# Attention with two heads side by side in TensorE's rows, masks added by matmul, and both score pairs of a unit issued first

## The edit

Keys and queries are kept as two f32r parts in place of three bf16 parts. Three slots of 16 rows make 48 rows a head; the even and the odd head of a pair stand in partitions 0 to 63 and 64 to 127, the rows between being the maxima and padding. Tiles for the maxima are issued in pairs, one of each row half; narrow diagonal tiles are put together until they fill 512 columns; the causal mask is added in PSUM by bf16 matmuls of `pick` and `mask`, and VectorE reduces each tile plainly. In a unit both score pairs come first, then (in units with two score pairs) one pair of tiles, then the values, then the remaining pairs of tiles. The values are stored 32 columns a head in place of 17.

```diff
-VW = DK + 1
+VW = 2 * DK
 PARTS = 3
-SLOTS = 6
+SLOTS = 3
 SR = SLOTS * DK
+HALF = 64
...
-                    sp.wait_ge(part3, 4 * j + m + 1)
-                    sp.dma_start(S["qk"][m // 2, j, :, m % 2].rearrange("a p n -> p a n"), qkp[:, m])\
-                        .then_inc(qk_st[m], 16)
+                    sp.wait_ge(rest1, 4 * j + m + 1)
+                    sp.dma_start(S["qkr"][m // 2, :, m % 2, :, bass.ds(CH * j, CH)]
+                                 .rearrange("a p n -> p a n"), qk2[:, m].bitcast(F32)).then_inc(qk_st[m], 16)
...
             def cut_qk(j):
-                def rest_of(m):
+                for m in range(4):
                     dve.wait_ge(part1, 4 * j + m + 1)
-                    nc.vector.tensor_tensor(rest[:, m, :], ps_p[:, m % 2, :], qkp[:, m, 0, :],
+                    nc.vector.tensor_tensor(qk2[:, m, 1, :], ps_p[:, m % 2, :], qk2[:, m, 0, :].bitcast(F32),
                                             ALU.subtract).then_inc(rest1, 1)
-                rest_of(0)
-                for m in range(4):
-                    dve.wait_ge(rest1, 4 * j + m + 1)
-                    nc.vector.tensor_copy(qkp[:, m, 1, :], rest[:, m, :]).then_inc(part2, 1)
-                    if m < 3:
-                        rest_of(m + 1)
-                    dve.wait_ge(part2, 4 * j + m + 1)
-                    nc.vector.tensor_tensor(qkp[:, m, 2, :], rest[:, m, :], qkp[:, m, 1, :],
-                                            ALU.subtract).then_inc(part3, 1)
...
-    A_WIDTH = {(qb, kc): CH if qb // 4 > kc else P * (qb % 4 + 1) for qb in range(8) for kc in range(qb // 4 + 1)}
-    by_width = {w: [(*tile, hh) for tile, width in A_WIDTH.items() if width == w * P for hh in range(HG)]
-                for w in (1, 2, 3, 4)}
-    A_SLOTS = [[by_width[w].pop() for w in ((1, 4, 3, 4, 4) if c0 == 0 else (2, 4, c0 // P))]
-               for _, _, c0 in B_UNITS]
-    A_TILES = [tile for slot in A_SLOTS for tile in slot]
-    A_FIRST = [sum(len(slot) for slot in A_SLOTS[:u]) for u in range(UNITS)]
+    FULL = [("full", qb, j) for qb in range(4, 8) for j in range(2)]
+    WIDE = [("diag", qb, j) for qb in (3, 7, 2, 6) for j in range(2)]
+    BOTH = [("diag", 1, None), ("diag", 5, None), ("diag", 0, None)]
+    KINDS = {"f": FULL, "w": WIDE, "b": BOTH}
+    A_SLOTS = [[KINDS[kind].pop() for kind in kinds]
+               for kinds in ("fw", "f", "f", "b", "fw", "fw", "fw", "fw", "fw", "ww", "b", "b")]
+    A_TILES = [(*slot, e) for slots in A_SLOTS for slot in slots for e in range(2)]
+    A_FIRST = [2 * sum(len(slots) for slots in A_SLOTS[:u]) for u in range(UNITS)]
...
-    Q_PART = [0, 0, 0, 1, 1, 2]
-    K_PART = [0, 1, 2, 0, 1, 0]
+    Q_PART = [0, 0, 1]
+    K_PART = [0, 1, 0]
     NB = 4
-    LOADS = 2 * SLOTS + 1
+    LOADS = 4 * SLOTS + 1
     NP = 4
     LAG = 2
     NA = 3
...
-        qst = [sb(f"q{n}", [P, 2, HG, CH], BF16) for n in range(NB)]
-        kst = [sb(f"k{n}", [P, 2, HG, CH], BF16) for n in range(NB)]
+        qst = [sb(f"q{n}", [P, 2, SEQ], F32R) for n in range(NB)]
+        kst = [sb(f"k{n}", [P, 2, SEQ], F32R) for n in range(NB)]
         vst = [sb(f"v{n}", [P, 2, TT, HG, VW]) for n in range(NB)]
         prob = [sb(f"prob{n}", [P, HG, CH]) for n in range(NP)]
         osb = sb("osb", [P, 2, CH])
-        mask = sb("mask", [P, CH])
+        pick = sb("pick", [P, 2, P], BF16)
+        mask = sb("mask", [P, 2, 4, HALF], BF16)
...
+        def before(t):
+            return t - NA if t >= NA else max(x for x in range(len(A_TILES)) if x % NA == t) - len(A_TILES)
...
                 for st, w, part in ((qst[k], 0, Q_PART), (kst[k], 1, K_PART)):
                     for slot in range(SLOTS):
-                        src = S["qk"][w, bass.ds(2 * b, 2), part[slot], k // 2,
-                                      64 * (k % 2):64 * (k % 2) + 64, :]
-                        sp.dma_start(st[DK * slot:DK * slot + DK].rearrange("d c h n -> d c (h n)"),
-                                     src.rearrange("c (d h) n -> d c (h n)", h=HG)).then_inc(loaded[k], 16)
+                        for e in range(2):
+                            row = HALF * e + DK * slot
+                            first = HALF * (k % 2) + 32 * e
+                            src = S["qkr"][w, part[slot], k // 2, first:first + 32, bass.ds(SEQ * b, SEQ)]
+                            sp.dma_start(st[row:row + DK].bitcast(F32), src.rearrange("(d j) n -> d j n", j=2))                                .then_inc(loaded[k], 16)
                 sp.dma_start(vst[k][:].rearrange("p c t h d -> p c (t h d)"),
                              S["v"][bass.ds(2 * b, 2), k].rearrange("c p n -> p c n")).then_inc(loaded[k], 16)
             def max_rows(k, at):
                 sp.wait_ge(s_read, at + 3)
-                for part in range(PARTS):
-                    sp.dma_start(qst[k][SR + part:SR + part + 1],
-                                 mrow[HG * part:HG * part + HG, :].rearrange("h (c n) -> h c n", c=2))\
-                        .then_inc(rows_in[k], 16)
+                for e in range(2):
+                    row = HALF * e + SR
+                    sp.dma_start(qst[k][row:row + PARTS].bitcast(F32).rearrange("a j n -> a (j n)"),
+                                 mrow[2 * PARTS * e:2 * PARTS * e + 2 * PARTS, :]).then_inc(rows_in[k], 16)
...
                     nc.scalar.activation(prob[u % NP][:, heads[0]:heads[-1] + 1, c0:]
-                                         .rearrange("p (a b) n -> p a b n", a=2),
+                                         .rearrange("p (j e) n -> p e j n", e=2),
                                          ps_s[:, pair_bank(k, at), :, 0:per * (CH - c0)]
-                                         .rearrange("p a (b n) -> p a b n", b=per), ACT.Exp, scale=DK ** -0.5)\
+                                         .rearrange("p e (j n) -> p e j n", j=per), ACT.Exp, scale=DK ** -0.5)\
...
-                for t, (qb, kc, hh) in enumerate(A_TILES):
-                    w = A_WIDTH[qb, kc]
-                    dst = mx[:, k % 2, max_slot(qb, kc), hh:hh + 1]
-                    src = ps_a[:, t % NA, 0:w]
-                    ready = len(A_TILES) * n + t + 1
-                    if qb // 4 == kc:
-                        wait_alone(dve, passed, a_ready, ready)
-                        nc.vector.tensor_tensor_reduce(src, src, mask[:, CH - w:], 1.0, NEG,
-                                                       ALU.add, ALU.max, dst).then_inc(a_read, 1)
+                for t, (kind, qb, j, e) in enumerate(A_TILES):
+                    bank = ps_a[:, t % NA]
+                    dve.wait_ge(a_ready, len(A_TILES) * n + t + 1)
+                    if kind == "full":
+                        dst, src = mx[:, k % 2, qb + 4, 2 * e + j:2 * e + j + 1], bank
+                    elif j is not None:
+                        dst, src = mx[:, k % 2, qb, 2 * e + j:2 * e + j + 1], bank[:, 0:a_width(qb)]
+                    elif qb:
+                        dst, src = mx[:, k % 2, qb, 2 * e:2 * e + 2], bank.rearrange("p (j n) -> p j n", j=2)
                     else:
-                        dve.wait_ge(a_ready, ready)
-                        nc.vector.tensor_reduce(dst, src, AX_X, ALU.max).then_inc(a_read, 1)
+                        dst = mx[:, k % 2, 0:8:4, 2 * e:2 * e + 2]
+                        src = bank.rearrange("p (q j n) -> p q j n", q=2, j=2)
+                    nc.vector.tensor_reduce(dst, src, AX_X, ALU.max).then_inc(a_read, 1)
...
-            def a_tile(n, k, t):
-                qb, kc, hh = A_TILES[t]
-                w = A_WIDTH[qb, kc]
-                if not (isinstance(n, int) and n == 0 and t < NA):
-                    pe.wait_ge(a_read, len(A_TILES) * n + t - NA + 1)
-                nc.tensor.matmul(ps_a[:, t % NA, 0:w],
-                                 qst[k][0:SR, qb // 4, hh, P * (qb % 4):P * (qb % 4) + P],
-                                 kst[k][0:SR, kc, hh, 0:w], start=True, stop=True).then_inc(a_ready, 1)
+            def a_pair(n, k, t):
+                kind, qb, j, _ = A_TILES[t]
+                banks = [ps_a[:, x % NA] for x in (t, t + 1)]
+                wide = a_width(qb)
+                if kind == "full":
+                    parts = [(qb, j, 0, 0, CH)]
+                elif j is not None:
+                    parts = [(qb, j, 0, qb // 4, wide)]
+                elif qb:
+                    parts = [(qb, i, wide * i, qb // 4, wide) for i in range(2)]
+                else:
+                    parts = [(q, i, P * (q // 2 + i), q // 4, P) for q in (0, 4) for i in range(2)]
+                last = [None, None]
+                for x, (q, i, at, kc, w) in enumerate(parts):
+                    for e in range(2):
+                        if x == 0 and not (isinstance(n, int) and n == 0 and t + e < NA):
+                            pe.wait_ge(a_read, len(A_TILES) * n + before(t + e) + 1)
+                        rows = slice(HALF * e, HALF * e + SR)
```

(159 more changed lines are left out.)

## The computation

```python
t = pixel_unshuffle(x)                       # (16, 1024 tokens, 256)
h = layernorm(gelu(t @ w1 + b1) @ w2 + b2) * gamma + beta        # 256 -> 1024 -> 256
n = layernorm(h)
q, k, v = (n @ W.T for W in (q_heads, k_heads, v_heads))         # 16 heads of 16
s = where(causal, q @ k.T / 4, -inf)                             # per head, 1024 x 1024
h = h + softmax(s) @ v @ output_proj.T
n = layernorm(h)
h = h + down(fake_quant(silu(gate(fake_quant(n))) * up(fake_quant(n))))   # 256 -> 704 -> 256
```

## Where the time went without the edit

| | before |
|---|---|
| median of 3 runs | 3812.98 us (3808.52 to 3818.34) |
| profiled execution | 3812.77 us, span 3810.5 us |
| TensorE busy | 3519.2 us, 92% |
| VectorE busy | 3247.0 us, 85% |
| ScalarE busy | 2066.8 us, 54% |
| GpSimd busy | 1345.2 us, 35% |
| mean granted clock | 0.975 |
| HBM traffic | 95 GB/s over the span |

### One profiled run, no edit

How to read it: one execution, slowest core, us unless ns; L and a number is a source line. 1 busy time by engine, 2 the same in 40 slices (tenths; PEclk the granted TensorE clock), 3 DMA queues, 4 the chain that set the end, 5 groups by cost and what they waited for, 6 DMA issues and landing times. The chain is left out here.

```text
span 3810.5 us, 84541 instructions
## 1 busy us (share of the span) xinstructions
PE 3519.2 (92%) x23080; PEld 1963.3 (52%) x23080; DVE 3247.0 (85%) x8290; ACT 2066.8 (54%) x2694; POOL 1345.2 (35%) x1750
## 2 busy tenths in 40 slices
PE   8999999999958999999999999999999899687998
PEld 7888888888842333333333333333333588232444
DVE  7888888887858889888888888888988598797998
ACT  2332223322213667667666676666766422686876
POOL 3444444444441222222222222222122244564777
PEclk9999999999977999999999999999999999899999
DMA  2222222222245445455455554545543587000333
GB/s 90 100 87 84 96 100 100 100 80 91 96 112 94 80 76 94 83 86 91 78 93 83 87 90 78 91 84 84 93 76 60 174 285 255 6 0 12 110 110 121
DMA packets 202633, 363.12 MB, mean 95 GB/s; under 512 B 22912, under 2 KB 123008, under 8 KB 202240
## 3 DMA queue, kind: packets, MB, share of 16 engines
q1 hardware_dynamic: 202496, 361.79, 41.0%
HBM read 208.08 MB, written 152.04 MB: 95 GB/s over the span
## 5 line engine op out<-in xcount | busy, mean ns | idle before, releaser
L724 ACT ACTIVATE p_prob<-p_ps_s 128x1024 f32<-128x1024 f32 (+2 forms) x1280 | 1145.5, 936 | 543.8 <-PE p_ps_s L868 542.7
L782 DVE CUSTOM_DVE_ANT_0 p_ps_a<-p_ps_a,p_mask 128x128 f32<-128x128 f32 (+3 forms) x2048 | 975.6, 511 | 179.8 <-PE p_ps_a L845 165.4
L845 PE MATMUL p_ps_a<-p_k,p_q 96*128 96x512 bf16 (+3 forms) x3072 | 888.9, 336 | 74.6 <-DVE p_mx L782 44.6
L689 POOL TENSOR_SCALAR_AFFINE_SELECT p_prob<-p_prob 128x512 f32<-128x512 f32 x512 | 324.9, 635 | 1399.5 <-ACT p_prob L724 1399.1
L845 PEld LDWEIGHTS p_ps_a<-p_k,p_q 96*128 96x128 bf16 x3072 | 292.0, 97 | 868.3 <-DVE p_mx L782 600.0
L868 PE MATMUL p_ps_s<-p_q,p_k 99*128 99x512 bf16 (+3 forms) x3072 | 708.4, 328 | 16.3 <-ACT p_mrow L713 5.7
L786 DVE TENSOR_REDUCE p_mx<-p_ps_a 128x1 f32<-128x512 f32 x1024 | 696.1, 686 | 30.1 <-PE p_ps_a L845 25.5
L884 PE MATMUL p_ps_o<-p_prob,p_v 128*17 128x512 f32 (+3 forms) x6144 | 651.1, 493 | 2.6 <-ACT p_osb L733 2.3
L868 PEld LDWEIGHTS p_ps_s<-p_q,p_k 99*128 99x128 bf16 x3072 | 275.4, 98 | 146.9 <-ACT p_mrow L713 20.9
L1331 PE MATMUL p_ps_gu<-yt,wgt 128*128 (+3 forms) x768 | 235.0, 388 | 69.4 <-DVE p_z L1440 31.9
L375 PE MATMUL p_ps_y<-p_w2h,p_gh 128*128 128x256 f32 x1024 | 291.7, 285 | 0.7 <-DVE p_gl L288 0.7
(11 more groups left out here) (171 smaller groups left out, 6011.4 us busy)
## 6 DMA issues: line engine op xcount, KB each, us to landing
scratch_qk<-p_qkp SPq DMA_DIRECT2D x128, 384.0 KB, 2.6
p_q<-scratch_qk SPq DMA_DIRECT2D x384, 128.0 KB, 4.3
p_k<-scratch_qk SPq DMA_DIRECT2D x384, 128.0 KB, 7.2
scratch_h<-p_h SPq DMA_DIRECT2D x64, 512.0 KB, 3.9
scratch_o<-p_osb SPq DMA_DIRECT2D x128, 256.0 KB, 4.7
p_o<-scratch_o SPq DMA_DIRECT2D x32, 1024.0 KB, 7.1
p_h<-scratch_h SPq DMA_DIRECT2D x64, 512.0 KB, 4.5
scratch_v<-p_vsb SPq DMA_DIRECT2D x32, 544.0 KB, 3.6
```

What stands on the lines that cost most here:

```text
L689: nc.gpsimd.affine_select(out=part, in_=part, compare_op=ALU.is_ge, fill=0.0, base=0, pattern=[[0, HG], [1, P]], channel_multiplier=-1).th ...
L724: nc.scalar.activation(prob[u % NP][:, heads[0]:heads[-1] + 1, c0:] .rearrange("p (a b) n -> p a b n", a=2), ps_s[:, pair_bank(k, at), :, ...
L782: nc.vector.tensor_tensor_reduce(src, src, mask[:, CH - w:], 1.0, NEG, ALU.add, ALU.max, dst).then_inc(a_read, 1)
L845: nc.tensor.matmul(ps_a[:, t % NA, 0:w], qst[k][0:SR, qb // 4, hh, P * (qb % 4):P * (qb % 4) + P], kst[k][0:SR, kc, hh, 0:w], start=True, ...
```

## Timing with the edit

The kernel now needs 0.5% less time.

| | before | after |
|---|---|---|
| median | 3812.98 us (3808.52 to 3818.34) | 3793.95 us (3788.64 to 3796.67) |
| ratio, 95% interval | | 0.995 (0.9935 to 0.9964) |
| span of the profiled run | 3810.5 us | 3794.9 us |
| first exp of attention starts at | 1191.2 us | 1137.4 us |
| attention, first to last exp | 1796.9 us, 28.08 a group | 1827.7 us, 28.56 a group |

The change gains 53.8 us ahead of attention's first exp and loses 30.8 us inside attention, which was to be where most of the gain lay; another 7.4 us are lost behind it, and no run looked into those. The marks for the stages are two rows of ScalarE's timeline (start, length in us) of the kernel before, then of the changed one.

A forecast was written before the change was run, and what follows sets the result against it. It took TensorE to set attention's pace, VectorE close behind; 3813 less 160 us in attention and 35 in the token stage is 3618, so it predicted 3620 us, 80% between 3450 and 3790.

The forecast's parts named there:

- its two sources: Whole kernel: attention gives 160 us (2.5 us a group times 64), the token stage some 35 us over 32 chunks.
- Row halves that stream together: Attention: two heads in the two row halves stream at once, so 15.4 us a group become about 7.7, or 8.3.
- 25.5 us a group in attention: Attention: a head group falls from about 28 us to 25.5, 2.5 us times 64, or 160 us.
- TensorE needs 23 to 24 us a group: Attention: TensorE's need is 12.6 us plus 8.3 for streaming plus 2 to 3 for the masks.
- The 8.3 us for 36 pairs of matmuls of 512 columns: Attention: scores and maxima streamed in both row halves, about 7.7 us, or 8.3 with f32r's 394 ns against bf16's 379.
- VectorE waits at places, some 2 us a group: Attention: pairs need two of three banks, the second pair comes behind the values; VectorE waits for TensorE, group 25.5 us.
- VectorE's own work: Attention: 38 tiles, 30 of 512 and eight of 384 columns, cost 21.8 us a group, only 1 us less.
- The token stage gives 35 us: Token stage: the third part's subtraction and the cast before it fall away, 1 to 2 us a chunk over 32 chunks.
- The way it might end slower: Attention: f32r weights load one after the other, halves do not stream together, masks add 3 us a group: 3970 us.

## Looking back

### Why the prediction was wrong

It forecast 3620 us, between 3450 and 3790; the time was 3793.95 us, outside the range and a tenth of the forecast gain. The direction was right, but the gain came from the smaller of its two sources.

**The main cause.** Attention did not get faster because each pair of tiles for the maxima waits for a read by VectorE in the middle of TensorE's order. Three banks hold one pair and a half, so the second matmul of a pair needs the bank of the first tile of the pair before. In the changed kernel that put the values 0.83 us behind the pair's first matmul, and 0.45 us when VectorE read only 64 columns of each tile. With all reads cut so, the changed kernel took 3597.45 us and 25.66 us for a group of four heads, against 3793.95 us and 28.56; the kernel before, cut alike, went only from 28.08 to 27.72. Cutting the reads of the pairs' first tiles alone gave 3623.78 us, of the second tiles alone, as much work, 3757.87 us. It is thus mainly one read in series, and not VectorE's load.

**Row halves that stream together: right.** The score matmuls of 512 columns took 67.0 us of TensorE for 336, against 102.7 for 344 before. The Trainium skill, "TensorEngine Tiling (Array Packing)", section "Key Properties", says that tiles of the array can load weights and multiply in parallel, and the trace agrees: the two weight loads of a pair take 0.19 us together, where one alone takes 0.18.

**25.5 us a group in attention: the step that failed.** It was 28.56 us, 3.06 more; times 64 groups that is 196 us, more than the 174 us that the time lay above the forecast. The forecast had two terms, 23 to 24 us for TensorE and some 2 us above it for waits at the three banks. With VectorE's reads cut the group took 25.66 us, and the full reads put 2.90 us on it. So about 2.2 of the 3.06 us lie in the first term and 0.9 in the second. By the forecast's own sum neither alone would have left its range (some 3756 and 3676 us); the two together did.

**TensorE needs 23 to 24 us a group: too low, the larger miss.** Its terms were sized as pure streaming. The 8.3 us for 36 pairs of matmuls of 512 columns are 0.23 us a pair (7.7 us times 394/379 would be 8.0), but the mask matmuls of a pair follow 0.34 us after its start, and two pairs of score matmuls take 0.54 us (2021.17 to 2021.71) and not 0.46. And the sum has no new wait of TensorE for ScalarE. In the changed kernel TensorE stood still for it 15.2 us in 14 groups, 1.09 us a group, at the score pairs, the turned maxima and the output bank, and 1.4 us with VectorE's reads cut, where the kernel before shows as good as none. No run takes these waits away, so what they cost is not shown. With the reads cut in both kernels the group fell by 2.06 us (27.72 to 25.66), where the forecast had TensorE's need fall by 4 to 5.

**VectorE waits at places, some 2 us a group: right place, wrong way of counting.** The forecast named the three banks and the second pair behind the values. It looked for VectorE's waits and not for TensorE's. What counts is the loop of both: diagonal pair, VectorE's read of its first tile, second matmul of the next pair, values, next diagonal pair. That loop is 2.77 us in a unit, while VectorE works 2.48 us of it. VectorE's own work was forecast well enough, 21.8 us a group; it was busy 484 of 600 us, about 23 a group, as its plain reads of 384 columns come 0.56 us apart and not the 0.48 us of the masked ones. The Trainium skill, "TensorEngine Tiling (Array Packing)", section "PSUM Bottleneck", warns that packing speeds up the matmuls and not the emptying of PSUM. The trace agrees that the gain was lost at the reading of PSUM, though through the order of the banks, since VectorE was not busy all the time.

**The token stage gives 35 us: right in kind, too small.** The first exp of attention started 53.8 us earlier. With the removed cast and subtraction put back into a spare tile the kernel took 3864.84 us, 71 us more, 66.8 us of it ahead of the first exp. The forecast allowed 1 to 2 us a chunk; in the window from 500 to 870 us TensorE went from 2188 to 2343 matmuls, which turns a chunk of some 33.8 us into 31.6, or 70 us over 32 chunks. Some 13 to 17 us of that are lost again elsewhere ahead of the first exp; where is open.

**The way it might end slower: it did not happen.** That was serial streaming of the row halves, with 3970 us. Attention did get slower, by 30.8 us, for another reason, the wait above.

**The order.** The change also put both score pairs ahead of the first pair of tiles, and the forecast gave this no term. With the pair of tiles between the two score pairs instead the kernel took 3907.64 us, 114 us more. There the second score pair too stands behind the wait.

### What to carry to other kernels

When tiles are issued in pairs, count the buffers in pairs: with three banks, a pair's second half waits for one particular read, and everything behind it in the engine's order waits too. Follow the loop from producer to reader and back through the in-order queue, and compare its length with each engine's own work; here both engines had room and the loop had none. What a fourth bank would give no run shows: VectorE alone needs 2.48 of the 2.77 us of such a unit, and the short reads took these away as well. To find such a read, shorten it on one half of the tiles and then on the other: the same work removed gave 170 us in one place and 36 us in the other.

### What the runs showed of the hardware that was not expected

The granted clock fell in attention with the tiles between the score pairs: 0.95 over 1400 to 2400 us, down to 0.85 in single 100 us windows, with TensorE busy 92%. It was 1.00 with TensorE busy 97% in the kernel before and 0.99 with 94% in the changed one. These windows are of one profile, but over the whole kernel the mean granted clock was 0.956 to 0.963 in all four executions of that order, against 0.968 to 0.972 in the changed kernel's five. What brings it down no run separates.

VectorE's cast of 128x512 from f32 took 1008 ns to bf16 and 420 ns to f32r in the same stretch of the kernel with the token work back (44 and 88 of them), and the subtraction into bf16 1151 ns against 712 ns into f32r. When the bf16 work was gone the f32r cast took 558 ns. Whether the type or what GpSimd does at that moment makes the difference stays open.
